# A Flamingo block on one core: new item orders at both ends, own PSUM banks for the last two tiles' second gate and up, and another order of the first loads

## The chip, the core and the metric

The kernel runs on one core of a Trainium2 chip. The metric is the device time of the whole program in microseconds. Three runs of the kernel before gave 140.95, 142.44 and 142.25 us (median 142.25). A core has five engines with an instruction stream each: PE (TensorE, matmuls and transposes), DVE (VectorE), ACT (ScalarE), POOL (GpSimd) and SP (SyncE, which here only starts DMAs). They run apart and wait for each other on semaphores.

## The reference

The input `x` is 32 sequences of 64 tokens with 128 features (2048 tokens), and so is the context `ctx`.

```python
# first half: gated cross attention, 16 heads of 8 features
h = layernorm(x)
q, k, v = h @ w_q.T, ctx @ w_k.T, ctx @ w_v.T
x = x + tanh(g_xattn) * (softmax(q k^T * 8**-0.5) v) @ w_o.T
# second half: gated mixture of 8 experts (64 features each), top 2, plus a shared one of 128
h = layernorm(x)
rw = softmax over the top 2 of (h @ Wr + expert_bias), zero elsewhere
y = sum_e rw[:, e] * ((silu(h @ Wg[e]) * (h @ Wu[e])) @ Wd[e])
y = y + (silu(h @ Sg) * (h @ Su)) @ Sd
x = x + tanh(g_ffn) * y
```

All experts are computed for every token; the router's weights set the unwanted ones to zero.

## The kernel before

The 2048 tokens are 16 tiles of 128 (two sequences each). Every tile passes through the same chain, and each step of it is an "item", a small function called with the tile's number `t`. The program lists the items of each engine in the order in which that engine runs them. An engine runs its list strictly in order, so an item that waits for a semaphore holds up everything behind it.

The items of a tile, in the order of the data:

- `load_context`, `load_x`, `load_ffn`: DMAs of the turned context and x of one tile (128 KB), of x in three batches (tiles 0 to 3, 4 to 9, 10 to 15) and of the expert weights in two parts. `ca` and `cb` are two blocks of constants; `cb` holds the identity for all transposes, the gates and the router's bias. The DMAs are started by SP and, three of them, by ACT.
- Attention: `projections` (PE) writes keys, values and queries into PSUM; `copy_keys`, `copy_queries`, `copy_values` (ACT) copy them out; `masked_keys` (POOL, for tile 0 DVE) spreads the keys over heads (`km`); `scores` (PE) writes `ps_s`; `maximum` and `shift` c=0, 1 (DVE) subtract the row maximum; `exponentials` (ACT), `probs_transposed` (PE), `copy_probs` (ACT), `weighted_values` (PE), `values_turned`, `inverse_denominators`, `divided_values` (`attn`) and `attention_output` (DVE), `output_projection` (PE), `first_residual` (DVE).
- Second norm: `second_stats`, `second_mean` (DVE), `second_inverse_root` (POOL), `second_norm` (ACT, `x2ln`), `second_norm_transposed` (PE, `X2T`), `copy_second_norm` (ACT, `x2h`) and `second_norm_rest` (DVE, `x2l`): two parts of a float32 number, so that the gate and up products are three fast passes each.
- Experts: the features are in two parts, f=0 (six experts, 384 columns) and f=1 (two experts and the shared one, 256 columns). `gate(t, f)` writes `ps_g`, `up(t, f)` writes `ps_u` (f=0 with the router's 8 columns behind it). `tanh` (ACT, `th`), `gated` (DVE, `sg`), `gated_up` (DVE, `hu`), then `weigh` (POOL, `hw`) multiplies by the router's weights `rw`; `products_transposed` (PE), `copy_products` (ACT, `hT`), `down` (PE, ten matmuls into `ps_o`), `second_residual` (DVE), and a store.
- Router: `router_logits`, `router_max`, `router_index` (DVE), `top_ratio` (ACT, `e21`), `top_share`, `top_picks`, `router_weights` (POOL). For the last tile they stand on DVE, as `last_denominator`, `last_share`, `last_second_share`, `last_picks`, `last_weights`, and `weigh(dve, 15, 0)` too.

PSUM has eight banks: four are `ps_s` (`s_banks[0..3]`; scores, transposed probabilities in 0 and 1, transposed products in 2 and 3), and one each `ps_g`, `ps_u`, `ps_qkv`, `ps_o`. So f=1 of the gate waits until DVE has read f=0 out of `ps_g` (`sg_done[0]`, line 770), and f=1 of up until `hu_ready[0]` (line 782).

The program has three parts. An opening, up to `scores(3)` and what goes with it; a loop over s = 4 to 12, one tile of attention and one of experts per turn; and an ending, written out, with the attention of tiles 13 to 15 and the experts of tiles 10 to 15. `down(t)` waits for `out_ready` of tile t-1, that is for DVE's `second_residual(t-1)`, since both use `Y2` in `ps_o`.

## Time and profile before

| | |
|---|---|
| runs | 140.95, 142.44, 142.25 us; median 142.25 |
| the profiled execution | 141.86 us, of which the span is 140.1 us |
| busy share of the span | PE 89%, DVE 82%, ACT 69%, POOL 67% |
| opening, to the first instruction of the loop on DVE | 0 to 28.5 us |
| loop, nine turns | 28.5 to 92.6 us, 7.1 us a turn |
| ending | 92.6 to 140.1 us, 47.5 us for what is some five turns of work |
| chain that ended last, by engine | PE 34%, DVE 22%, ACT 16%, POOL 12%, issue 9%, DMA 4% |
| granted TensorE clock | full (2.4 GHz), but for 3.4 us near the end at half (1.2 GHz) |

All times below are of this execution, in microseconds from the start of the span. A duration in the trace includes an engine's fixed latency at the end, which overlaps with the next instruction of the same engine: two instructions that stand one behind the other start some 0.05 to 0.1 us sooner than the sum of durations says.

### The profile page before, as it was taken

To read this page: it belongs to the slowest core of one execution; us is meant where nothing else is said; L and a number is where in the kernel's file an instruction comes from. 1 tells how busy PE (TensorE), PEld (TensorE's weight loads), DVE (VectorE), ACT (ScalarE), POOL (GpSimd) and SP (SyncE) were. 2 spreads that over 40 slices of the span, in tenths; PEclk is the share of its full clock that TensorE was granted. 3 is DMA by queue.
4 is the path that set the end of the run, shared out by engine and by line. 5 is a ranking of instruction groups with operands and counts; after the bars stand their busy time and mean duration, and the time that the engine had idled before them with its cause. 6 is when DMAs were issued, how large, how long until landed. Compare 5 with 4: busy or idle time off the path is not lost.

```text
span 140.1 us, 4392 instructions
## 1 busy us (share of the span) xinstructions
PE 124.1 (89%) x1512; PEld 106.1 (76%) x1512; DVE 114.4 (82%) x365; ACT 96.8 (69%) x278; POOL 94.2 (67%) x218
## 2 busy tenths in 40 slices
PE   7669679897999999999999999999998999792983
PEld 7557358776697979797979797969796878681962
DVE  3269999999898989898989897989997979846151
ACT  3259978868696979797878888887958494443320
POOL 1063534889796878997878879986489768883020
PEclk9999999999999999999999999999999999999689
DMA  4995010000002020102020201010000000000100
GB/s 126 244 407 181 5 37 7 0 2 5 0 2 61 0 61 0 56 7 59 0 61 0 56 5 56 7 59 0 23 0 26 0 19 0 19 5 2 37 19 19
DMA packets 5637, 5.86 MB, mean 42 GB/s; under 512 B 624, under 2 KB 4848, under 8 KB 5616
## 3 DMA queue, kind: packets, MB, share of 16 engines
q1 hardware_dynamic: 5184, 5.06, 11.5%
q10 hardware_dynamic: 432, 0.52, 1.5%
q8 instruction: 12, 0.20, 0.6%
q14 instruction: 9, 0.07, 0.2%
HBM read 4.54 MB, written 1.05 MB: 40 GB/s over the span
## 4 chain that ended last, share of the span: by engine, by line
PE 34%; DVE 22%; ACT 16%; POOL 12%; issue 9%; DMA 4%; ACTq 1%; DVEq 0%; POOLq 0%
PE ps_o L811 8%; DVE sg L580 5%; ACT hT L367 5%; DMA ctx<-ctx_x 4%; ACT pT L342 4%; ACT th L357 4%; DVE probs L520 4%; DVE row_max L513 3%; PE ps_o L748 3%; DVE attn L535 2%; PE ps_g L771 2%; POOL km L249 2%; PE ps_s L800 2%; PE ps_g L767 2%; PE ps_qkv L695 2%
## 5 line engine op out<-in xcount | busy, mean ns | idle before, releaser
L238 POOL TENSOR_TENSOR hw<-hu,rw 128x256 f32<-128x256 f32 (+1 forms) x31 | 22.6, 736 | 12.5 <-DVE rw L614 7.2
L811 PE MATMUL ps_o<-we,hT 128*128 128x128 f32 x160 | 21.2, 280 | 2.9 <-DVE x_all L618 2.5
L811 PEld LDWEIGHTS ps_o<-we,hT 128*128 128x128 f32 x160 | 20.2, 196 | 3.4 <-issue 3.4
L580 DVE SCALAR_TENSOR_TENSOR sg<-th,ps_g 128x384 f32<-128x384 f32 (+1 forms) x32 | 15.1, 473 | 8.7 <-ACT th L357 8.5
L336 ACT ACTIVATE probs<-probs,rstd 128x512 f32<-128x512 f32 x32 | 21.7, 717 | 0.3
L249 POOL TENSOR_TENSOR km<-kT,ca 128x512 f32<-128x512 f32 x15 | 15.6, 1042 | 7.4 <-ACT kT L311 7.4
L513 DVE TENSOR_REDUCE row_max<-ps_s 128x16 f32<-128x1024 f32 x16 | 19.4, 1211 | 1.2 <-PE ps_s L717 1.1
L520 DVE TENSOR_TENSOR probs<-ps_s,row_max 128x512 f32<-128x512 f32 x32 | 20.3, 667 | 0.1
L367 ACT COPY hT<-ps_s 128x384 f32<-128x384 f32 (+1 forms) x32 | 12.7, 435 | 8.5 <-PE ps_s L800 7.1
L357 ACT ACTIVATE th<-ps_g 128x384 f32<-128x384 f32 (+1 forms) x32 | 14.4, 451 | 5.2 <-PE ps_g L773 4.4
L342 ACT COPY pT<-ps_s 128x512 f32<-128x512 f32 x26 | 15.5, 597 | 1.4 <-PE ps_s L733 0.4
L733 PE MATMUL ps_s<-cb,probs 128*128 128x128 f32 x104 | 15.5, 273 | 0.8 <-ACT probs L336 0.8
L587 DVE TENSOR_TENSOR hu<-sg,ps_u 128x384 f32<-128x384 f32 (+1 forms) x32 | 15.2, 474 | 0.3
L771 PE MATMUL ps_g<-we_lo,x2h 128*128 128x384 f32 (+1 forms) x32 | 12.9, 404 | 0.9 <-DVE sg L580 0.7
L800 PE MATMUL ps_s<-cb,hw 128*128 128x128 f32 x80 | 13.0, 283 | 0.5 <-DVE hw L238 0.3
L453 POOL TENSOR_SCALAR pick<-cb,top_atf,top_p 128x8 f32<-128x8 f32 x30 | 12.0, 407 | 1.6
L733 PEld LDWEIGHTS ps_s<-cb,probs 128*128 128x128 f32 x104 | 12.1, 141 | 1.2 <-ACT probs L336 1.1
L326 ACT COPY vx<-ps_qkv 64x64 f32<-64x64 f32 x60 | 12.4, 206 | 0.5
L717 PE MATMUL ps_s<-km,qT 32*64 32x256 f32 x256 | 11.0, 399 | 1.1 <-POOL km L249 0.9
L771 PE MATMUL ps_u<-we_lo,x2h 128*128 128x392 f32 (+1 forms) x32 | 11.2, 350 | 0.1
L748 PE MATMUL ps_o<-pT,vx 128*32 128x64 f32 x512 | 10.5, 222 | 0.5 <-ACT pT L342 0.4
L800 PEld LDWEIGHTS ps_s<-cb,hw 128*128 128x128 f32 x80 | 9.6, 145 | 1.4 <-issue 0.8
(106 smaller groups left out, 307.8 us busy)
## 6 DMA issues: line engine op xcount, KB each, us to landing
ctx<-ctx_x SPq DMA_DIRECT2D x14, 128.0 KB, 2.3
out<-x_all SPq DMA_DIRECT2D x16, 64.0 KB, 1.5
x_all<-x SPq DMA_DIRECT2D x2, 384.0 KB, 7.4
we<-w_ffn SPq DMA_DIRECT2D x1, 576.0 KB, 7.6
we<-w_ffn SPq DMA_DIRECT2D x1, 388.0 KB, 6.3
ca<-consts_a SPq DMA_DIRECT2D x1, 258.0 KB, 3.3
ctx<-ctx_x ACTq DMA_DIRECT2D x2, 128.0 KB, 4.6
x_all<-x ACTq DMA_DIRECT2D x1, 256.0 KB, 5.6
```

The lines of the kernel that those rows point to most:

```text
L238: eng.tensor_tensor(hw[:, part[f]].rearrange("p (e f) -> p e f", f=FE), hu[:, part[f]].rearrange("p (e f) -> p e f", f=FE), rw[:, e0:e1].r ...
L336: act.activation(half, half, ACT.Exp, scale=rstd1[:, t:t + 1]).then_inc(probs_ready[c], 1)
L342: act.copy(pT[:, 4 * c:4 * c + 4, :], pT_bank(t, c).rearrange("p (c t) -> p c t", t=P)).then_inc(pT_copied[c], 1)
L357: act.activation(th[:, part[f]], ps_g[:, 0:width[f]], ACT.Tanh, scale=0.5).then_inc(th_ready[f], 1)
L367: act.copy(hT[:, chunks[f][0]:chunks[f][-1] + 1, :], hT_bank(f).rearrange("p (c t) -> p c t", t=P)).then_inc(hT_copied[f], 1)
L513: dve.tensor_reduce(row_max[:].rearrange("p (q h) -> p q h", h=4), ps_s[:, :, 0:4 * SEQ].rearrange("p q (h k) -> p q h k", k=SEQ), AX.X, A ...
L520: dve.tensor_tensor(probs[:, t % 2, heads, :].rearrange("p (q h) k -> p q h k", h=4), ps_s[:, 2 * c:2 * c + 2, 0:4 * SEQ].rearrange("p q ( ...
L580: dve.scalar_tensor_tensor(sg[:, part[f]], th[:, part[f]], 1.0, ps_g[:, 0:width[f]], ALU.add, ALU.mult).then_inc(sg_done[f], 1)
L733: mm = pe.transpose(pT_bank(t, c)[:, P * i:P * (i + 1)], probs[:, t % 2, h:h + 2, :].rearrange("p h k -> p (h k)"), ident)
L771: pe.matmul(out_cols, x2h[:], we_lo[:, cols], start=True, stop=False)
L800: mm = pe.transpose(hT_bank(f)[:, P * i:P * (i + 1)], hw[:, P * c:P * (c + 1)], ident)
L811: mm = pe.matmul(Y2, hT[:, c, :], we[:, E_D + P * c:E_D + P * (c + 1)], start=(c == 0), stop=(c == CHUNKS - 1))
```

## The change

The reference, the work and nearly all instructions stay. Four things change.

1. The first loads. `x` of tiles 0 to 3 moves from ACT's queue (second there) to SP's (second, behind `ca`). `cb` moves from SP's queue (second) to ACT's (third), and the context of tile 2 from SP's (third) to ACT's (fourth). The context of tile 1 becomes the second load of ACT's queue; it was the third.
2. For tiles 14 and 15 the second gate is written to `ps_qkv` and the second up to `s_banks[0]`, which by then are no longer needed for their own work. They wait for that instead of for the first gate and up to be read; `second_norm_transposed(15)` waits for `gated(14, 0)` instead of `gated(14, 1)`.
3. The lists of the opening are made anew on all engines but SP: `copy_values` and `round_weights` come earlier on ACT, `masked_keys(1)` and `first_inverse_roots(1)` earlier on POOL, `tile_stats` and `tile_mean` earlier on DVE, `projections(3)` earlier on PE. `masked_keys(4)` now follows the second `split_weights`.
4. The lists of the ending are made anew on all engines. The loop's own body is the same.

```diff
+        OWN = n_tiles - 2
+        def gate_bank(t, f):
+            return ps_qkv if f == 1 and t >= OWN else ps_g
+        def up_bank(t, f):
+            return s_banks[0] if f == 1 and t >= OWN else ps_u
...
             sp.dma_start(ca[:], consts_a).then_inc(consts_in[0], 16)
-            sp.dma_start(cb[:], consts_b).then_inc(consts_in[1], 16)
-            load_context(sp, 2)
+            load_x(sp, 0)
             load_ffn(0)
...
             load_context(act, 0)
-            load_x(act, 0)
             load_context(act, 1)
+            act.dma_start(cb[:], consts_b).then_inc(consts_in[1], 16)
+            load_context(act, 2)
...
-                    pe.wait_ge(sg_done[1], t)
+                    pe.wait_ge(sg_done[0 if t > OWN else 1], t)
                 pe.wait_ge(x2ln_ready, t + 1)
                 pe.transpose(X2T, x2ln[:], ident).then_inc(x2T_ready, 1)
...
                 if f == 0:
                     pe.wait_ge(x2l_ready, t + 1)
+                elif t < OWN:
+                    pe.wait_ge(sg_done[0], t + 1)
+                elif t == OWN:
+                    pe.wait_ge(vx_ready, n_tiles)
                 else:
-                    pe.wait_ge(sg_done[0], t + 1)
-                three_passes(ps_g, g_cols[f], g_ready[f])
+                    pe.wait_ge(sg_done[1], t)
+                three_passes(gate_bank(t, f), g_cols[f], g_ready[f])
...
                 if f == 0:
+                    pe.wait_ge(hu_ready[0 if t > OWN else 1], t)
+                    pe.wait_ge(x2l_ready, t + 1)
+                elif t < OWN:
+                    pe.wait_ge(hu_ready[0], t + 1)
+                elif t == OWN:
+                    pe.wait_ge(pT_copied[0], n_tiles)
+                else:
                     pe.wait_ge(hu_ready[1], t)
-                    pe.wait_ge(x2l_ready, t + 1)
-                else:
-                    pe.wait_ge(hu_ready[0], t + 1)
-                three_passes(ps_u, u_cols[f], u_ready[f])
+                three_passes(up_bank(t, f), u_cols[f], u_ready[f])
...
-            first_inverse_roots(0); masked_keys(pool, 1); masked_keys(pool, 2); split_weights(0)
-            masked_keys(pool, 3); second_inverse_root(0); masked_keys(pool, 4); split_weights(1)
-            second_inverse_root(1); top_share(0); first_inverse_roots(1); top_picks(0)
+            masked_keys(pool, 1); first_inverse_roots(0); masked_keys(pool, 2); split_weights(0)
+            masked_keys(pool, 3); second_inverse_root(0); first_inverse_roots(1); split_weights(1)
+            masked_keys(pool, 4); second_inverse_root(1); top_share(0); top_picks(0)
```

The new lists as instructions, at three places. The first is PE near the end of the program. Before, two transposes of `products_transposed(13, 1)`, `gate(15, 0)`, `down(13)` (the rows of `ps_o<-we,hT`), `products_transposed(14, 0)` and the start of `gate(15, 1)`:

```order
L800 MATMUL ps_s<-cb,hw 128x128 [waits hw_ready1,hT_copied1,shifted1]
L800 MATMUL ps_s<-cb,hw 128x128
L771 MATMUL ps_g<-we_lo,x2h 128x384 [waits x2l_ready]
L772 MATMUL ps_g<-we_hi,x2h 128x384
L773 MATMUL ps_g<-we_hi,x2l 128x384
L811 MATMUL ps_o<-we,hT 128x128 [waits out_ready,hT_copied0,x1_done,pv_turned]
L811 MATMUL ps_o<-we,hT 128x128 x2
L811 MATMUL ps_o<-we,hT 128x128 [waits hT_copied1]
L811 MATMUL ps_o<-we,hT 128x128
L800 MATMUL ps_s<-cb,hw 128x128 [waits hw_ready0,hT_copied0,shifted1]
L800 MATMUL ps_s<-cb,hw 128x128 x2
L771 MATMUL ps_g<-we_lo,x2h 128x256 [waits sg_done0]
```

And in the change, the same stretch with `gate(15, 0)`, `up(15, 0)`, `gate(15, 1)` and the start of `down(13)`:

```order
L781 MATMUL ps_g<-we_lo,x2h 128x384 [waits x2l_ready]
L782 MATMUL ps_g<-we_hi,x2h 128x384
L783 MATMUL ps_g<-we_hi,x2l 128x384
L781 MATMUL ps_u<-we_lo,x2h 128x392 [waits x2l_ready,hu_ready0]
L782 MATMUL ps_u<-we_hi,x2h 128x392
L783 MATMUL ps_u<-we_hi,x2l 128x392
L781 MATMUL ps_qkv<-we_lo,x2h 128x256 [waits sg_done1]
L782 MATMUL ps_qkv<-we_hi,x2h 128x256
L783 MATMUL ps_qkv<-we_hi,x2l 128x256
L829 MATMUL ps_o<-we,hT 128x128 [waits out_ready,hT_copied0,x1_done,pv_turned]
L829 MATMUL ps_o<-we,hT 128x128 x2
L829 MATMUL ps_o<-we,hT 128x128 [waits hT_copied1]
```

The second gate of tile 15 stood behind `down(13)` and two transposes and wrote `ps_g`; now it stands ahead of all of them and writes `ps_qkv`, and its wait is for the second gate of tile 14 to be read.

The second place is DVE over the same stretch: the first row is `router_logits(15)`, `x_all<-ps_o,g_half,x_all` is a `second_residual` (here of tiles 12 and 13), and `den2` begins the last router. Before:

```order
L567 TENSOR_TENSOR logits<-ps_u,cb 128x8 [waits u_ready0,rw_done]
L571 MAX top<-logits 128x8 [waits logits_done]
L575 MAX_INDEX top_at<-top,logits 128x8 [waits top_done]
L580 SCALAR_TENSOR_TENSOR sg<-th,ps_g 128x384 [waits th_ready0,hu_ready0]
L594 TENSOR_TENSOR den2<-e21,pows 128x1 [waits e21_ready,hw_ready1]
L587 TENSOR_TENSOR hu<-sg,ps_u 128x384 [waits sg_done0,u_ready0,hw_ready0]
L598 RECIPROCAL top_p<-den2 128x1 [waits den2_done]
L599 CAST top_atf<-top_at 128x8
L618 SCALAR_TENSOR_TENSOR x_all<-ps_o,g_half,x_all 128x128 [waits y2_ready] x2
L580 SCALAR_TENSOR_TENSOR sg<-th,ps_g 128x256 [waits th_ready1,hu_ready1]
L603 TENSOR_TENSOR top_p<-e21,top_p 128x1 [waits p1_done]
L587 TENSOR_TENSOR hu<-sg,ps_u 128x256 [waits sg_done1,u_ready1,hw_ready1]
```

In the change, from `second_residual(12)` on, with both parts of tile 14's and tile 15's gates:

```order
L627 SCALAR_TENSOR_TENSOR x_all<-ps_o,g_half,x_all 128x128 [waits y2_ready]
L571 TENSOR_TENSOR x2l<-ps_g,x2h 128x128 [waits x2h_ready]
L589 SCALAR_TENSOR_TENSOR sg<-th,ps_qkv 128x256 [waits th_ready1,hu_ready1]
L596 TENSOR_TENSOR hu<-sg,ps_s 128x256 [waits sg_done1,u_ready1,hw_ready1]
L576 TENSOR_TENSOR logits<-ps_u,cb 128x8 [waits u_ready0,rw_done]
L589 SCALAR_TENSOR_TENSOR sg<-th,ps_g 128x384 [waits th_ready0,hu_ready0]
L580 MAX top<-logits 128x8 [waits logits_done]
L589 SCALAR_TENSOR_TENSOR sg<-th,ps_qkv 128x256 [waits th_ready1,hu_ready1]
L584 MAX_INDEX top_at<-top,logits 128x8 [waits top_done]
L596 TENSOR_TENSOR hu<-sg,ps_u 128x384 [waits sg_done0,u_ready0,hw_ready0]
L603 TENSOR_TENSOR den2<-e21,pows 128x1 [waits e21_ready,hw_ready1]
L627 SCALAR_TENSOR_TENSOR x_all<-ps_o,g_half,x_all 128x128 [waits y2_ready]
```

`second_residual(12)`, on which `down(13)` waits, stood behind both f=0 products of tile 15; now it stands ahead of the second norm of tile 15. `second_residual(13)` stands behind `den2`, and both `gated` of tile 15 come before the first product with up.

The third place is ACT's start: its DMAs and its first copies (keys `kT`, queries `qT`, values `vx`). Before:

```order
L257 DMA ctx<-ctx_x 128x256
L252 DMA x_all<-x 128x512
L257 DMA ctx<-ctx_x 128x256
L292 ACT_TABLE_LOAD
L292 ACTIVATE wq<-ps_o 128x128 [waits wq_centred]
L311 COPY kT<-ps_g 128x128 [waits first_keys_ready,km_ready,vx_set]
L318 COPY qT<-ps_qkv 128x128 [waits qkv_ready]
L311 COPY kT<-ps_u 128x128 [waits qkv_ready,km_ready]
L326 COPY vx<-ps_qkv 64x8x8 x4
L297 ACTIVATE g_tanh<-cb 128x2 [waits consts_b_in]
L299 ACTIVATE g_half<-g_tanh 128x1 [waits tanh_done]
```

And in the change:

```order
L266 DMA ctx<-ctx_x 128x256 x2
L298 DMA cb<-consts_b 128x274
L266 DMA ctx<-ctx_x 128x256
L301 ACT_TABLE_LOAD
L301 ACTIVATE wq<-ps_o 128x128 [waits wq_centred]
L320 COPY kT<-ps_g 128x128 [waits first_keys_ready,km_ready,vx_set]
L327 COPY qT<-ps_qkv 128x128 [waits qkv_ready]
L335 COPY vx<-ps_qkv 64x8x8 x4
L320 COPY kT<-ps_u 128x128 [waits qkv_ready,km_ready]
L306 ACTIVATE g_tanh<-cb 128x2 [waits consts_b_in]
L308 ACTIVATE g_half<-g_tanh 128x1 [waits tanh_done]
```

`copy_values(0)` now precedes `copy_keys(1)`, and the keys of tile 2 precede the values of tile 1.

## Rows read from the trace of the kernel before

**Rows 1.** Busy time per stretch: start:end, length, engines, clock, DMA share, GB/s

```profile
72.00:79.00 7.00, 6.95 (x92) 6.13 (x92) 6.37 (x22) 5.70 (x17) 5.55 (x13) 1.00 0.09 23
121.00:127.00 6.00, 5.02 (x35) 4.09 (x33) 3.19 (x14) 3.03 (x9) 5.39 (x14) 1.00 0.01 3
127.00:131.00 4.00, 1.49 (x12) 1.52 (x13) 1.59 (x7) 0.51 (x2) 0.24 (x1) 0.96 0.06 18
131.00:134.50 3.50, 3.50 (x20) 3.50 (x19) 1.87 (x8) 1.24 (x3) 0.02 (x1) 0.56 0.07 19
```

**Rows 2.** Chain that ended last, from 128 us on: start, length, what

```profile
128.09 0.15 DVE den L594
128.30 0.56 DVE hu L587
...
129.00 0.26 DVE x_all L618
...
133.38 0.42 DVE hu L587
133.80 0.41 DVE pick L608 x2
...
134.44 0.57 DVE hw L238
...
137.77 0.35 DVE x_all L618
```

**Rows 3.** Timeline of the ending: start, length, engine, line, operation, idle before

```profile
100.18 0.69 PE L717 MATMUL ps_s<-km,qT 32*64 32x256 f32 x16
...
107.84 0.69 PE L717 MATMUL ps_s<-km,qT 32*64 32x256 f32 x16
...
120.15 0.44 PE L771 MATMUL ps_g<-we_lo,x2h 128*128 128x384 f32 x1
...
124.54 0.29 DVE L562 TENSOR_TENSOR x2l<-ps_g,x2h 128x128 fp32r<-128x128 f32 x1 [0.77 <-ACT x2h L353]
...
125.83 1.41 POOL L238 TENSOR_TENSOR hw<-hu,rw 128x384 f32<-128x384 f32 x2
...
126.22 0.42 PE L771 MATMUL ps_g<-we_lo,x2h 128*128 128x384 f32 x1
...
129.51 1.43 PE L811 MATMUL ps_o<-we,hT 128*128 128x128 f32 x10 [2.52 <-DVE x_all L618]
...
131.23 0.56 PE L771 MATMUL ps_g<-we_lo,x2h 128*128 128x256 f32 x1
```

**Rows 4.** DMA issues of the first loads: queue, size, us to landing

```profile
x_all<-x ACTq DMA_DIRECT2D x1, 256.0 KB, 5.6
cb<-consts_b SPq DMA_DIRECT2D x1, 137.0 KB, 4.7
```

**Rows 5.** Timeline, 6 to 29 us: the opening

```profile
6.73 0.87 DVE L496 BATCH_NORM_STATS2 st<-x_all 128x6 f32<-128x128 f32 x4 [0.22 <-DMA x_all<-x]
...
7.42 0.49 PE L695 MATMUL ps_u<-ctx,ca 128*128 128x128 f32 x2 [1.65 <-DMA ctx<-ctx_x]
...
9.08 1.23 DVE L513 TENSOR_REDUCE row_max<-ps_s 128x16 f32<-128x1024 f32 x1 [1.06 <-PE ps_s L717]
...
14.94 1.84 POOL L420 TENSOR_TENSOR we_lo<-we,we_hi 128x776 fp32r<-128x776 f32 x1 [1.07 <-ACT we_hi L303]
...
15.75 1.17 DVE L535 TENSOR_TENSOR attn<-pv,rden 128x128 f32<-128x128 f32 x1
...
18.55 1.28 DVE L520 TENSOR_TENSOR probs<-ps_s,row_max 128x512 f32<-128x512 f32 x2
...
20.54 0.69 PE L717 MATMUL ps_s<-km,qT 32*64 32x256 f32 x16 [0.87 <-POOL km L249]
...
28.47 0.42 DVE L580 SCALAR_TENSOR_TENSOR sg<-th,ps_g 128x256 f32<-128x256 f32 x1
```

**Rows 6.** Line 535 over the run: ns min/median/max, first and last start

```profile
L535 DVE TENSOR_TENSOR attn<-pv,rden x16: 282/293/1181, 15.8 to 118.8; 128x128 f32<-128x128 f32 x16
```

141 lines of the change are left out of this document (71 added, 70 removed).

## Prediction

> **What bounds the kernel now.** I read the busy time by stretches first. In a turn of the loop PE is busy 6.95 of 7.00 us and nothing else is as full; in the last 19 us that ends: PE has 5.02 of 6.00, then 1.49 of 4.00, then 3.50 of 3.50 at a granted clock of 0.56 [rows 1]. So the loop, which the change doesn't touch, is bound by PE's order, and the ending by handovers. The chain of waits says which: from 128 us on it runs over DVE's last products and the last router to `down(15)` and its residual [rows 2]. The timeline has the one large hole: `down(13)` starts at 129.51 after 2.52 us of idle PE, released by a `second_residual` [rows 3]. That is `second_residual(12)`, at 129.00 [rows 2]; its input, `down(12)`, had been ready since about 126, but on DVE it stands behind both f=0 products of tile 15, which wait for that tile's tanh. Behind `down(13)` on PE stands `gate(15, 1)`, which starts at 131.23, 5 us after `gate(15, 0)` at 126.22 [rows 3], although the two need the same input.
>
> Then the opening. PE waits 1.65 us for a context (tile 1's, third on ACT's queue) at 7.42; DVE can begin its statistics at 6.73 and the first maximum at 9.08 [rows 5]. Later `attn` of tile 0 takes 1.17 us from 15.75 [rows 5], where half of its kind take 0.29 [rows 6], and `scores(3)` starts at 20.54, after 0.87 us of waiting for POOL's keys of tile 3, though DVE was done with its shifts at 18.55 + 1.28 = 19.83 [rows 5].
>
> **Ending, from tile 14's gate on.** I follow the new lists by hand: an item starts when its engine is free and its inputs are there, durations as in the rows. Where the change arrives at `gate(14, 0)` I take 120.15, as before [rows 3] (the middle is below). The steps on PE: `gate(14, 1)` has its own bank and follows at 120.7; `up(14, 0)` 121.1; `down(12)` 121.6; `up(14, 1)` 122.7; the transpose of tile 15's norm 123.1, before about 123.8. POOL's `second_inverse_root(15)` is what it needs and doesn't come sooner, so this item gains 0.7 us. `x2l` of tile 15 then starts at 123.9 instead of 124.54 [rows 3]. Now `gate(15, 0)` starts at 124.2 instead of 126.22, since `down(12)` and `up(15, 0)` are no longer ahead of it; `up(15, 0)` 124.8; `gate(15, 1)` at 125.4 instead of 131.23 [rows 3], its wait for `gated(14, 1)` being over at 124.4; `down(13)` 125.7, since `second_residual(12)` is done at 123.3.
>
> POOL's part hardly moves: both `hw` of tile 14 take 1.41 us from 125.83 [rows 3], and I find 125.6 to 127.05. So `products_transposed(14, 0)` at 126.8 and (14, 1) at 127.1 find them there, `up(15, 1)` runs at 127.4 and is done at 128.0. On DVE: `gated(15, 0)` 125.7 (its tanh and, by its place, `router_logits(15)`, which waits for POOL's `rw` of tile 14 at 125.6), `gated(15, 1)` 126.6 (tanh of its own bank), `gated_up(15, 0)` 127.1, then den2, `second_residual(13)`, the two shares and the picks. From den2 to rw these are 0.15 for den2 and 0.41 for the two picks [rows 2], and some 0.8 for the others: 127.6 to 129.0. `gated_up(15, 1)` takes 0.42 [rows 2], so `weigh(dve, 15, 0)` starts at 129.4 where it was 134.44. From there to the end nothing changes: 140.1 - 134.44 = 5.66 us [rows 2], which gives an end at 135.0. The ending's last part gives 5.1 us. Of that, 2.5 are the hole ahead of `down(13)`, about 1.1 the stretch at half clock, and 1.5 the orders and banks.
>
> The half clock needs its own look. PE was busy 1.49 of the 4 us before it fell, and in the 3.5 us after it the clock was 0.56 [rows 1], the lower of its levels, 1.2 GHz. In the new order PE has no gap over 1 us until it waits for the last `weigh` at 129.1, so I expect full clock there. A last `down` at half clock would cost its share: ten matmuls 1.43 us at full clock, half as much again at the lower, with the five transposes 0.8 us.
>
> Bounds of this term: nothing beyond the 2.5 us hole, if the rest is taken by waits that I don't see; 5.5 at most, as POOL's `hw` of tile 14 can't be earlier. I take 4.3, since a replay with no unseen wait is a best case, but each step of it has its row.
>
> **Middle, 92.6 to 120 us.** Followed the same way, the lists here resemble the loop's. `scores(13)` and its maximum come 1.1 us sooner, but `scores(14)` and `scores(15)` now stand behind copies of products on ACT, and I find them at 100.8 and 108.6 instead of 100.18 and 107.84 [rows 3]. What stood behind them before (ups of tiles 11 and 12, `gated_up(11, 0)`) comes sooner in exchange, and at the transpose of tile 14's norm I am at 118.7 to 119.1, before 119.1. I take nothing; from -0.7 to +1.5, the upper end being twice the delay of `scores(15)`.
>
> **Opening.** The queues first. On ACT's, 384 KB stood ahead of tile 1's context and that of tile 0; now only 128 KB. x took 5.6 us to land as second on that queue and `cb` 4.7 us as second on SP's [rows 4]. By the bytes ahead of each on its queue, I estimate tile 1's context at 5.4, `cb` (third on ACT's) at 6.8, x at 7.1 and tile 2's context at 7.4. `scores(0)` then runs at 6.9, and DVE, which has its statistics first, starts 0.4 us later than 6.73 and goes on into the first maximum without a wait: 8.45 instead of 9.08 [rows 5]. The gain is 0.6 us; had x landed as before it would be 1.05; if it is 1 us later there is none.
>
> Then two waits. `we_lo` runs on POOL from 14.94 for 1.84 us, and `attn`, started at 15.75, ends 0.14 after it: 1.17 us instead of 0.29 [rows 5, 6]. With `round_weights(0)` ahead of the first copies of probabilities, `we_lo` runs from 12.6 to 14.4, and `attn` at 15.2: 0.9 us are saved. And the keys of tile 3 are masked by 18.0, ahead of the shifts: 0.65 us. Against it, the new place of `masked_keys(4)` behind the second `split_weights` puts a long POOL operation beside `attn` of tile 2, as one stood before, and tile 1's norm a little later: 0.2 us lost. Sum: 0.6 + 0.9 + 0.65 - 0.2 = 2.0 us sooner into the loop. The loop's turns depend on their own chain, so this shift is kept. Bounds: 2.6 with the loads at their best, 0.6 with only the loads if new collisions take the rest. I take 1.6, their middle.
>
> The Trainium skill states this collision (SBUF — State Buffer, "two separate sides"): POOL and DVE share a pair of ports, and of two instructions that want it one blocks for the whole length of the other. The trace agrees for `attn`, whose end follows that of `we_lo` by 0.14 us. By that rule the 0.9 us is not a gain of order but of chance: any `attn` may meet another POOL operation, and the sum would then be 5.0 in place of 5.9.
>
> **Sum.** 4.3 + 0 + 1.6 = 5.9 us. Against the profiled execution's 141.86 us that is 136.0. Its median stands 0.4 above it, at 142.25; I keep 136.0.
>
> **The rivals.**
> 1. The opening's gain is lost, the ending's kept: `attn` of tiles 0 to 3 meets `km` or `we_lo` elsewhere (each up to 0.9 us), or x lands 1 us late. For: 1.18 us at worst in sixteen [rows 6], and DVE has no slack there. 141.86 - 4.3 + 0.5 = 138.1.
> 2. The ending gives only its hole: the clock falls all the same, or the last router's items, now on the path ahead of `gated_up(15, 1)`, wait for `e21` or POOL's `hw` of tile 14. 141.86 - 2.5 - 1.0 = 138.4, or with rival 1, 140.
> 3. No change: the hole moves, e.g. DVE stands in `second_norm_rest(15)` for x2h while `gated(14, 1)` is ready, and PE waits in turn for it; and the middle costs 1.5. About 141.5. Against: all steps up to 125 are within 0.7 us of old ones.
> 4. Slower: PE's clock falls in the ending for long. There PE is busy 5.02 of 6.00 us [rows 1], less than in the loop. `gate(15, 1)`'s first matmul took 0.56 us in the slow stretch where the same on 384 columns took 0.42 at full clock [rows 3]; the work there goes at some two thirds of the speed, so each us of slow clock costs about 0.35. With 25 us of it, from tile 12 on, 8.7 us: 144.7. It decides from 17 us on. Against: before, only 3.5 us were slow, after a gap that is gone.
>
> On the clock, the Trainium skill (TensorE: Matmul & The Clock Gate, "HAM oscillation") has it that gaps in PE's work bring it down. The trace agrees with the direction: the fall came behind the hole of 2.52 us.
>
> **How the numbers follow.** Forecast 0.62, from 134.0 to 137.4 by the terms' bounds (4.3 + 0.8, 1.6 + 1.0; and 3.5 with 1.0). Rival 1 0.15, rival 2 0.13, rival 3 0.07, rival 4 0.03. The range 133.8 to 138.9 holds the forecast and most of rivals 1 and 2. A change of under 1% can't be told from none here (140.8 to 143.7): faster 0.89, same 0.07, slower 0.04.
>
> **What would show each step.** In the changed profile: the first maximum at about 8.5; `attn` of tile 0 under 0.4 us; `scores(3)` at about 18.5 with no wait for km; the first `sg` of the loop at 26.5 to 27; 7.1 us a turn; `gate(15, 1)` within 1.5 us of `gate(15, 0)`, no PE gap over 1 us ahead of `down(13)`, full clock to the end; from the loop's end to the end of the span 43 us in place of 47.5. I am wrong if `second_residual(12)` still ends after `gated(15, 0)`, or if the loop's turns lengthen.

## The result and the profile after

Four executions of the changed kernel took 134.93 to 135.20 us, median 135.15; the kernel before, on the same chip, had a median of 141.67. The ratio is 0.954, with an interval of 0.947 to 0.960: 4.6% faster. Executions that took over 1.5% longer than the fastest of the same kernel are left out of this and every other ratio and group below. The profiled execution took 135.20 us, its span is 133.4. The prediction, 136.0 with a range from 133.8 to 138.9, holds it.

Busy time by stretches, the same columns as [rows 1]:

```profile
121.00:127.00 6.00, 5.66 (x45) 5.31 (x45) 4.40 (x20) 3.79 (x11) 4.09 (x11) 1.00 0.04 12
127.00:131.00 4.00, 3.29 (x25) 2.62 (x24) 1.55 (x6) 0.75 (x2) 0.77 (x1) 1.00 0.12 33
131.00:134.50 3.50, 0.06 (x1) 0.00 (x0) 0.35 (x1) 0.00 (x0) 0.00 (x0) 1.00 0.07 19
```

PE is busy 3.29 us of the stretch from 127 to 131 where it was 1.49, and the granted clock is 1.00 to the end. (These are the same times and not the same work, which ends 6.7 us sooner here; the steps below compare the same work.) The timeline of the ending, for the steps of [rows 3]: `scores(14)` and `scores(15)`, `gate(14, 0)`, `x2l` of tile 15, `gate(15, 0)`, `gate(15, 1)`, both `hw` of tile 14 on POOL, `down(13)`, `second_residual(13)` and `down(14)`:

```profile
99.73 0.69 PE L727 MATMUL ps_s<-km,qT 32*64 32x256 f32 x16
...
107.40 0.69 PE L727 MATMUL ps_s<-km,qT 32*64 32x256 f32 x16
...
118.55 0.44 PE L781 MATMUL ps_g<-we_lo,x2h 128*128 128x384 f32 x1
...
122.52 0.29 DVE L571 TENSOR_TENSOR x2l<-ps_g,x2h 128x128 fp32r<-128x128 f32 x1 [0.80 <-ACT x2h L362]
...
122.88 0.43 PE L781 MATMUL ps_g<-we_lo,x2h 128*128 128x384 f32 x1
...
124.02 0.28 PE L781 MATMUL ps_qkv<-we_lo,x2h 128*128 128x256 f32 x1
...
124.17 1.41 POOL L247 TENSOR_TENSOR hw<-hu,rw 128x384 f32<-128x384 f32 x2
...
124.38 1.28 PE L829 MATMUL ps_o<-we,hT 128*128 128x128 f32 x10
...
126.16 0.35 DVE L627 SCALAR_TENSOR_TENSOR x_all<-ps_o,g_half,x_all 128x128 f32<-128x128 f32 x1
...
126.76 1.35 PE L829 MATMUL ps_o<-we,hT 128*128 128x128 f32 x10 [0.20 <-ACT hT L376]
```

`gate(15, 1)` stands 1.14 us behind `gate(15, 0)`, where it was 5.01; `down(13)` follows without a wait where 2.52 us stood. The chain that ended last, the pieces that answer [rows 2]:

```profile
126.09 0.15 DVE den L603
...
127.77 0.56 DVE hw L247
...
131.09 0.35 DVE x_all L627
```

The last `weigh` starts at 127.77 instead of 134.44, 6.67 us sooner, and from there to the end of the span it is 5.6 us, as before.

The opening, for [rows 5]: first PE's `projections(1)` and DVE's statistics, `scores(0)` with its wait, the first maximum, `projections(2)`, then `attn` of tile 0, `scores(3)` and the first `sg` of the loop:

```profile
6.51 0.49 PE L705 MATMUL ps_u<-ctx,ca 128*128 128x128 f32 x2 [0.53 <-DMA ctx<-ctx_x]
6.64 0.87 DVE L505 BATCH_NORM_STATS2 st<-x_all 128x6 f32<-128x128 f32 x4
...
8.01 0.69 PE L727 MATMUL ps_s<-km,qT 32*64 32x256 f32 x16 [0.57 <-DMA cb<-consts_b]
...
8.80 1.22 DVE L522 TENSOR_REDUCE row_max<-ps_s 128x16 f32<-128x1024 f32 x1 [0.89 <-PE ps_s L727]
9.02 0.49 PE L705 MATMUL ps_qkv<-ctx,ca 128*128 128x128 f32 x2 [0.32 <-DMA ctx<-ctx_x]
...
16.05 0.29 DVE L544 TENSOR_TENSOR attn<-pv,rden 128x128 f32<-128x128 f32 x1
...
19.35 0.69 PE L727 MATMUL ps_s<-km,qT 32*64 32x256 f32 x16
...
27.46 0.42 DVE L589 SCALAR_TENSOR_TENSOR sg<-th,ps_g 128x256 f32<-128x256 f32 x1
```

`attn` takes 0.29 us instead of 1.17 and `scores(3)` doesn't wait for keys. The loop begins 1.0 us sooner, its second turn 1.4 (34.69 for 36.06), and the turns behind the first keep their 7.1 us. What is gained within the first turn is in another `attn`, that of tile 3, which lies on the chain that ended last in both traces. Before, and in the change:

```profile
32.47 1.18 DVE L535 TENSOR_TENSOR attn<-pv,rden 128x128 f32<-128x128 f32 x1
...
31.54 0.73 DVE L544 TENSOR_TENSOR attn<-pv,rden 128x128 f32<-128x128 f32 x1
```

Each ends 0.14 or 0.15 us behind the `km` that POOL writes beside it (until 33.50 and 32.13). It takes 1.15 to 1.18 us in the traces of every version below with the old lists of the opening, and 0.71 to 0.74 in those of every version with new ones.

**Where the 6.67 us are.** To the loop's last turn (its `sg` at 84.40, before 85.77) 1.37; from there to `gate(14, 0)` (118.55 for 120.15) 0.23; from there to the last `weigh` 5.07.

### The profile page after: what moved, and what is told of

Read it like the earlier page. It is cut to its first block, busy times and chain, and to the rows that moved or that the text cites. A ratio compares the mean times of both kernels' runs of the same rounds, so it can differ in the third digit from the quotient of the medians.

```text
span 133.4 us, 4392 instructions
## 1 busy us (share of the span) xinstructions
PE 122.7 (92%) x1512; PEld 105.1 (79%) x1512; DVE 112.8 (85%) x365; ACT 97.4 (73%) x278; POOL 93.8 (70%) x218
## 4 chain that ended last, share of the span: by engine, by line
PE 36%; DVE 24%; ACT 22%; issue 9%; DMA 5%; ACTq 1%; DVEq 0%
PE ps_o L829 7%; DVE sg L589 6%; ACT hT L376 6%; ACT pT L351 5%; DMA ctx<-ctx_x 5%; ACT th L366 5%; PE ps_o L758 4%; ACT probs L345 4%; DVE row_max L522 3%; DVE probs L529 3%; PE ps_qkv L705 3%; PE ps_g L777 3%; PE ps_s L743 3%; PE ps_g L781 3%; PE ps_g L783 2%
## 5 line engine op out<-in xcount | busy, mean ns | idle before, releaser
L829 PE MATMUL ps_o<-we,hT 128*128 128x128 f32 x160 | 20.6, 275 | 0.6 <-ACT hT L376 0.6
L589 DVE SCALAR_TENSOR_TENSOR sg<-th,ps_g 128x384 f32<-128x384 f32 (+1 forms) x30 | 14.3, 478 | 6.0 <-ACT th L366 5.7
L366 ACT ACTIVATE th<-ps_g 128x384 f32<-128x384 f32 (+1 forms) x30 | 13.6, 453 | 3.8 <-PE ps_g L783 3.1
L596 DVE TENSOR_TENSOR hu<-sg,ps_u 128x384 f32<-128x384 f32 (+1 forms) x30 | 14.5, 482 | 0.4 <-issue 0.2
L320 ACT COPY kT<-ps_qkv 128x128 f32<-128x128 f32 x14 | 3.7, 267 | 12.2 <-PE ps_qkv L711 12.1
L818 PE MATMUL ps_s<-cb,hw 128*128 128x128 f32 x80 | 12.2, 273 | 0.4 <-DVE hw L247 0.4
L781 PE MATMUL ps_g<-we_lo,x2h 128*128 128x384 f32 (+1 forms) x30 | 12.0, 399 | 0.3
L758 PEld LDWEIGHTS ps_o<-pT,vx 128*32 128x32 f32 x512 | 7.9, 109 | 3.6 <-DVE x_all L558 1.3
```

Of the source, the lines that this page charges most:

```text
L366: act.activation(th[:, part[f]], gate_bank(t, f)[:, 0:width[f]], ACT.Tanh, scale=0.5).then_inc(th_ready[f], 1)
L589: dve.scalar_tensor_tensor(sg[:, part[f]], th[:, part[f]], 1.0, gate_bank(t, f)[:, 0:width[f]], ALU.add, ALU.mult).then_inc(sg_done[f], 1)
L758: mm = pe.matmul(PV[32 * quad:32 * quad + 32, b, c, :, :], vx[:, t % 2, QUADS * b + quad, c, :], pT[:, 2 * quad + c, cols].rearrange("p (k ...
L781: pe.matmul(out_cols, x2h[:], we_lo[:, cols], start=True, stop=False)
L829: mm = pe.matmul(Y2, hT[:, c, :], we[:, E_D + P * c:E_D + P * (c + 1)], start=(c == 0), stop=(c == CHUNKS - 1))
```

## The experiments

Each ratio is to the kernel before on the same chip. The mean granted clock of every execution is recorded too, and it parts those of the kernel before: of 60 that ran beside the experiments, 22 had 0.997 or more, with a median of 141.07 us, and 38 had 0.985 to 0.988, with a median of 142.34. So I also give medians at full clock, against 141.07.

**The ending alone, the opening alone.** The kernel before with the new lists of the ending and the own banks; the kernel before with the new loads and the new lists of the opening.

```diff
+            return ps_qkv if f == 1 and t >= OWN else ps_g
...
+            return s_banks[0] if f == 1 and t >= OWN else ps_u
...
-            gated(14, 1); second_norm_rest(15); gated_up(14, 1); router_logits(15); router_max(15); router_index(15)
+            gated_up(14, 0); router_index(14); second_residual(12); second_norm_rest(15); gated(14, 1)
...
```

> The kernel before with the new ending alone (lists of the ending and the own banks), loads and opening as before. Theory (two independent gains): the loop starts and ends where it did before (first loop product on DVE at about 28.5 us, end of the loop at 92.6), and the ending takes 42.2 us in place of 47.5: 5.3 us faster, ratio about 0.963. Rival (the new ending profits only from what the new opening leaves behind, such as statistics made earlier): 3 us or less.

> The kernel before with the new loads and the new lists of the opening alone; ending and banks as before. Theory (two independent gains): the loop starts about 1.0 us sooner and leaves its first turn 1.35 us sooner, and all of it reaches the end: ratio about 0.990. Rival (the ending of before waits on something that doesn't move): no change, 0.997 to 1.003.

Measured: ending 136.60 us, 0.962 (0.957 to 0.968), at full clock 136.51; opening 140.29 us, 0.989 (0.983 to 0.996), at full clock 139.8 (two executions). At full clock they give 4.6 and 1.3 us, together 5.9; the changed kernel, run again beside later experiments, is at 135.29, 5.8 below. So the two ends add up within 0.1 us. (The 5.3 us of the theory for the ending were reckoned from the two traces, of which only the one before has a stretch at half clock; it costs 0.7 there, as shown below.)

> The changed kernel once more, on the chip of the runs beside it, to have its opening and its time for comparison. Both theories: about 135.15 us, ratio 0.954; the first maximum on VectorE within 0.5 us of 8.80.

Measured: 135.29 us (135.25 to 135.54), ratio 0.956 (0.949 to 0.962). Its first maximum stood at 9.39 us, 0.6 later than in the first profile: the landing of the loads differs that much from one execution to the next.

**Only `second_residual(12)` sooner**, in the kernel before:

```diff
-            gated(14, 1); second_norm_rest(15); gated_up(14, 1); router_logits(15); router_max(15); router_index(15)
-            gated(15, 0); last_denominator(15); gated_up(15, 0); last_share(15); second_residual(12)
+            gated(14, 1); second_norm_rest(15); gated_up(14, 1); second_residual(12); router_logits(15); router_max(15); router_index(15)
+            gated(15, 0); last_denominator(15); gated_up(15, 0); last_share(15)
```

> The kernel before with one item moved on VectorE: second_residual(12) ahead of router_logits(15) instead of behind last_share(15). Theory (the hole of 2.5 us in front of down(13) is the largest single cost of the old ending, and the half clock follows from it): the hole goes, the clock stays full, the last weigh on VectorE starts at about 131.2 in place of 134.4, 3.2 us faster, ratio 0.977. Rival (the tail is bound by the last router's items and not by PE's order): at most 1 us faster.

Measured: 138.59 us, 0.977 (0.968 to 0.985); at full clock 138.19. Its timeline, with the residual, `down(13)` and the last `weigh`:

```profile
126.28 0.35 DVE L618 SCALAR_TENSOR_TENSOR x_all<-ps_o,g_half,x_all 128x128 f32<-128x128 f32 x1 [0.59 <-PE ps_o L811]
...
127.35 1.28 PE L811 MATMUL ps_o<-we,hT 128*128 128x128 f32 x10
...
131.53 0.56 DVE L238 TENSOR_TENSOR hw<-hu,rw 128x384 f32<-128x384 f32 x1
```

`down(13)` has no wait. At full clock this one move gives 2.9 us: the hole that [rows 3] show, and a little of what stood behind it.

**The hole filled instead of closed**: ten pairs of matmuls on zeros ahead of `down(13)`.

```diff
-            up(15, 0); products_transposed(13, 1); gate(15, 0); down(13); products_transposed(14, 0); gate(15, 1)
+            up(15, 0); products_transposed(13, 1); gate(15, 0); keep_warm(10, s_banks[1]); down(13); products_transposed(14, 0); gate(15, 1)
```

> The kernel before with ten matmuls of zeros (some 2.2 us, into a bank that is free) between gate(15, 0) and down(13), so that TensorE is busy in the hole but down(13) starts as late as before. Theory (the stretch at half clock behind the hole costs 1.1 us of its own, on the path): the clock stays full to the end and the kernel is 1.1 us faster, ratio 0.992; second_residual(12) still ends at about 129.2. Rival (the half clock is hidden behind other waits, or comes all the same): no change.

Measured: 141.20 us, 0.996 (0.992 to 0.999). The filling, `down(13)` and the last `weigh` in the timeline, and the busy time of the stretch in which the clock had been 0.56 [rows 1]:

```profile
126.60 2.39 PE L684 MATMUL ps_s<-zeros 128*128 128x128 f32 x20
...
129.29 1.35 PE L811 MATMUL ps_o<-we,hT 128*128 128x128 f32 x10 [0.29 <-DVE x_all L618]
...
133.54 0.56 DVE L238 TENSOR_TENSOR hw<-hu,rw 128x384 f32<-128x384 f32 x1
```

```profile
131.00:134.50 3.50, 2.29 (x21) 2.13 (x19) 2.33 (x9) 1.03 (x3) 0.91 (x1) 1.00 0.07 19
```

From `down(13)` to the last `weigh` it is 4.25 us here, 4.93 in the trace before (129.51 to 134.44): the half clock had cost 0.68 us there, not 1.1. It isn't always that little. An execution of another kernel with the old ending (the loads alone, below) has the lower clock from half a microsecond into `down(13)` on, granted 0.82 on average from 127 to 131, and takes 5.49 us for the same piece:

```profile
129.13 2.06 PE L811 MATMUL ps_o<-we,hT 128*128 128x128 f32 x10 [2.52 <-DVE x_all L618]
...
134.62 0.56 DVE L238 TENSOR_TENSOR hw<-hu,rw 128x384 f32<-128x384 f32 x1
```

That is 1.24 us, the distance between the two groups of the kernel before (1.27). With the filling, eight of ten executions had the full clock, and these had a median of 141.1, as the kernel before at full clock: filling keeps the clock more often and gives nothing besides.

**The new order with the old banks.** The changed kernel with f=1 of the last two tiles' gate and up in `ps_g` and `ps_u` again; the waits follow, and `gated(14, 1)` and its tanh must precede tile 15's norm.

```diff
-        OWN = n_tiles - 2
+        OWN = n_tiles
...
-            copy_products(12, 1); top_ratio(14); second_norm(15); tanh(14, 1); copy_second_norm(15)
+            copy_products(12, 1); top_ratio(14); tanh(14, 1); second_norm(15); copy_second_norm(15)
...
-            gated_up(14, 0); router_index(14); second_residual(12); second_norm_rest(15); gated(14, 1)
-            gated_up(14, 1); router_logits(15); gated(15, 0); router_max(15); gated(15, 1); router_index(15)
+            gated_up(14, 0); router_index(14); second_residual(12); gated(14, 1)
+            second_norm_rest(15); gated_up(14, 1); router_logits(15); gated(15, 0); router_max(15); gated(15, 1); router_index(15)
```

> The changed kernel with the second gate and up of tiles 14 and 15 back in ps_g and ps_u, with the waits of before; the lists are those of the change, but gated(14, 1) ahead of second_norm_rest(15) and tanh(14, 1) ahead of second_norm(15), without which it would stand still. Theory (the banks are worth more than half of what the ending gains beyond the hole and the half clock, that is of 1.9 us): gate(14, 1) waits 0.8 us for gated(14, 0), gate(15, 1) 0.9 us for gated(15, 0) and up(15, 1) for gated_up(15, 0); 1.0 to 1.9 us slower than the changed kernel. Rival (the last items on VectorE are the bound and the banks only shift waits of TensorE): 0.5 us slower or less.

Measured: 138.20 us (138.14 to 138.44), 0.977 (0.970 to 0.983), 2.9 us above the changed kernel, more than either theory gave. The second gates of tiles 14 and 15, the last tanh, the last `weigh`:

```profile
120.61 0.39 PE L781 MATMUL ps_g<-we_lo,x2h 128*128 128x256 f32 x1 [1.25 <-DVE sg L589]
...
126.88 0.39 PE L781 MATMUL ps_g<-we_lo,x2h 128*128 128x256 f32 x1 [0.83 <-DVE sg L589]
...
127.53 0.38 ACT L366 ACTIVATE th<-ps_g 128x256 f32<-128x256 f32 x1 [1.50 <-PE ps_g L783]
...
130.72 0.55 DVE L247 TENSOR_TENSOR hw<-hu,rw 128x384 f32<-128x384 f32 x1
```

Both second gates wait for DVE to read the first, 1.25 and 0.83 us, and each wait is handed on: the gate of tile 14 is 1.44 us late, that of tile 15 2.86, the last `weigh` 2.95. This kernel has the new opening too, worth 1.3 us at full clock, so the ending's new order without own banks (and with the two places that the old banks force) gives 141.07 - 1.3 - 138.20 = 1.6 us, less than the 2.9 of the single move of `second_residual(12)`. This order needs the banks; whether another order could do without them isn't shown.

**Loads alone, lists alone**, each in the kernel before:

```diff
             sp.dma_start(ca[:], consts_a).then_inc(consts_in[0], 16)
-            sp.dma_start(cb[:], consts_b).then_inc(consts_in[1], 16)
-            load_context(sp, 2)
+            load_x(sp, 0)
...
```

```diff
-            copy_values(1); exponentials(0, 0); exponentials(0, 1); copy_keys(2); copy_queries(2); copy_probs(0, 0)
-            copy_probs(0, 1); round_weights(0); exponentials(1, 0); exponentials(1, 1); copy_values(2)
+            copy_keys(2); copy_values(1); exponentials(0, 0); exponentials(0, 1); round_weights(0); copy_probs(0, 0)
+            copy_queries(2); copy_probs(0, 1); exponentials(1, 0); copy_values(2); exponentials(1, 1)
...
```

> The kernel before with the new order of the first loads and the old lists everywhere. Before, the first maximum started at 9.08 us and the loop's first product (sg) at 28.47. In the two profiles of the changed kernel the first maximum started at 8.80 and 9.39, in that with the new opening at 8.61, so the loads by themselves are worth between nothing and 0.5 us. Theory (the loads give little, the lists the rest): first maximum at 8.6 to 9.1, attn of tile 0 at 1.17 us, scores(3) waits for POOL's keys, loop's first sg at 28.0 to 28.5, ratio 0.998 (0.3 us). Rival (the loads give what the prediction said, 0.6 us or more, and the lists lose some of theirs): ratio 0.994, sg at 27.7 or sooner. Second rival: copies in the old order on ACT (keys of tile 1 ahead of the values of tile 0) now meet data that is there sooner, and the gain is nil: ratio 1.000.

> The kernel before with the new lists of the opening on all engines and the old order of the first loads; old ending. Opening as a whole gave 1.55 us (ratio 0.9891). Theory: of that the lists carry 1.0 to 1.3 us by two places, attn of tile 0 at 0.29 instead of 1.17 us and no wait of scores(3) for POOL's keys of tile 3; the distance from the first maximum to the loop's first sg falls from 19.39 us to 18.4 or less; ratio 0.992 (1.1 us). Rival: lists and loads need each other (with the old loads tile 1's projections are late, and the values of tile 0 are copied ahead of keys that could go first), then attn of tile 0 is long all the same or stands later, the distance stays above 19 us, and the ratio is 0.998 or more.

Measured: loads 141.57 us, 0.998 (0.994 to 1.002), at full clock 140.85; lists 139.93 us, 0.989 (0.985 to 0.993), at full clock 139.70. The loads are worth 0.2 us, which the interval can't tell from none (in their trace the first maximum and the loop's first `sg` both stand 0.34 us sooner, at 8.74 and 28.13); the lists 1.4. The timeline with the lists alone, first maximum, `attn`, `scores(3)` and `sg`:

```profile
9.19 1.22 DVE L513 TENSOR_REDUCE row_max<-ps_s 128x16 f32<-128x1024 f32 x1 [1.15 <-PE ps_s L717]
...
16.31 0.29 DVE L535 TENSOR_TENSOR attn<-pv,rden 128x128 f32<-128x128 f32 x1
...
19.61 0.69 PE L717 MATMUL ps_s<-km,qT 32*64 32x256 f32 x16
...
27.54 0.42 DVE L580 SCALAR_TENSOR_TENSOR sg<-th,ps_g 128x256 f32<-128x256 f32 x1
```

The loop begins at 27.54 with a first maximum at 9.19, and at 27.46 in the changed kernel with one at 8.80: of 0.39 us there, 0.08 arrive. The first exponentials start 2.04 or 2.05 us behind the first maximum in the three traces with the old lists (kernel before, loads alone, `round_weights(0)` alone) and 2.05 to 2.29 us behind it in the four with the change's, so there something else can hold them, by up to 0.25 us. What the loads are worth under the new lists isn't shown: between the two traces of the changed kernel the first maximum itself moved by 0.6 us, and the loop's first `sg` by 0.34.

**`round_weights(0)` ahead of the copied probabilities**, alone, in the kernel before:

```diff
-            copy_values(1); exponentials(0, 0); exponentials(0, 1); copy_keys(2); copy_queries(2); copy_probs(0, 0)
-            copy_probs(0, 1); round_weights(0); exponentials(1, 0); exponentials(1, 1); copy_values(2)
+            copy_values(1); exponentials(0, 0); exponentials(0, 1); copy_keys(2); copy_queries(2); round_weights(0)
+            copy_probs(0, 0); copy_probs(0, 1); exponentials(1, 0); exponentials(1, 1); copy_values(2)
```

> The kernel before with one item moved on ScalarE: round_weights(0) ahead of copy_probs(0, 0) and (0, 1), as in the change. Theory (attn of tile 0 stood still because we_lo held the port it needs): GpSimd's we_lo starts about 1.3 us sooner and ends before attn starts; attn of tile 0 takes 0.3 us instead of 1.17; the copies of probabilities come 0.8 us later, so weighted_values(0) does too, and the two nearly cancel: the loop starts 0 to 0.4 us sooner. Rival (attn waited for something else): attn of tile 0 still takes over 0.8 us, and the loop starts 0.5 us or more later.

Measured: 141.84 us, 1.000 (0.995 to 1.005): no difference that could be measured. `we_lo`, `weighted_values(0)` and `attn` in its timeline:

```profile
13.70 1.84 POOL L420 TENSOR_TENSOR we_lo<-we,we_hi 128x776 fp32r<-128x776 f32 x1
14.65 0.65 PE L748 MATMUL ps_o<-pT,vx 128*32 128x64 f32 x32 [0.71 <-ACT pT L342]
...
16.13 0.29 DVE L535 TENSOR_TENSOR attn<-pv,rden 128x128 f32<-128x128 f32 x1
```

`attn` is down to 0.29 us, since `we_lo` is over at 15.54. But the cast to `we_hi` now stands on ACT ahead of the copied probabilities, and `weighted_values(0)` comes 5.69 us behind the first maximum (8.96) where it came 5.19 behind (14.27 - 9.08). Of the 0.9 us about 0.4 is left: the loop's first `sg` stands at 27.98 instead of 28.47, and 0.12 of that came with the first maximum.

**`cb` ahead of tile 1's context**, in the changed kernel, with `scores(0)` ahead of `projections(1)`; then the same with less filling ahead of `scores(1)`; then the same with two more edits on ACT and PE.

```diff
             load_context(act, 0)
-            load_context(act, 1)
             act.dma_start(cb[:], consts_b).then_inc(consts_in[1], 16)
+            load_context(act, 1)
...
-            projections(0); projections(1); pe.wait_ge(consts_in[1], 16); scores(0); projections(2)
-            keep_warm(5, ps_o); scores(1); probs_transposed(0, 0); probs_transposed(0, 1); keep_warm(3, ps_o)
+            projections(0); pe.wait_ge(consts_in[1], 16); scores(0); projections(1); projections(2)
+            keep_warm(1, ps_o); scores(1); probs_transposed(0, 0); probs_transposed(0, 1); keep_warm(4, ps_o)
...
-            copy_keys(0); copy_queries(0); copy_values(0); copy_keys(1); gate_factors(); copy_queries(1)
-            copy_keys(2); copy_values(1); exponentials(0, 0); exponentials(0, 1); round_weights(0); copy_probs(0, 0)
-            copy_queries(2); copy_probs(0, 1); exponentials(1, 0); copy_values(2); exponentials(1, 1)
+            copy_keys(0); copy_queries(0); copy_values(0); copy_keys(1); copy_queries(1)
+            copy_values(1); exponentials(0, 0); copy_keys(2); exponentials(0, 1); round_weights(0); copy_probs(0, 0)
+            copy_queries(2); copy_probs(0, 1); gate_factors(); exponentials(1, 0); copy_values(2); exponentials(1, 1)
```

This is the third version. The first had `keep_warm` of 5 and 3, as the changed kernel, and `gate_factors` in its old place, the second 1 and 7; all have POOL's `first_inverse_roots(0)` ahead of `masked_keys(1)`.

> The changed kernel with another opening: cb second on ScalarE's queue and the context of tile 1 third; scores(0) ahead of projections(1) on TensorE; first_inverse_roots(0) ahead of masked_keys(1) on GpSimd; copy_values(1) and exponentials(0, 0) ahead of copy_keys(2) on ScalarE. Theory (in the changed kernel cb, landing at 8.0 instead of my 6.8, is what the first scores wait for, and the opening is a chain from there): cb lands by about 6.9, the first maximum starts at about 8.0 instead of 8.8, 0.6 to 0.8 us faster than the changed kernel. Rival (the first 8 us are bound by the bytes of all loads, the next one is late instead): no difference of more than 0.3 us.

> The changed kernel with cb as the second load of ACT's queue, scores(0) ahead of projections(1), and four of the five filling matmul pairs that stood ahead of scores(1) moved behind probs_transposed(0, 1). With all five in front, scores(1) started at 13.47 us in an execution with half clock there, and at 11.41 in the changed kernel. Theory (the filling matmuls took back the 0.4 us by which the first maximum came sooner): first maximum at 8.4, scores(1) at 11.2 or sooner, second maximum at 11.9 instead of about 12.1, loop's first sg at 27.1 instead of 27.46, ratio to the kernel before 0.951 against 0.9536 to 0.9555 of the changed kernel. Rival (tile 1's context, now third on its queue, sets scores(1) through POOL's keys of tile 1): second maximum at 12.0 or later and no gain, ratio 0.954 to 0.957. Second rival: with less filling PE's clock stands lower in part of the opening: slower, ratio above 0.957.

Measured: 135.38 us (0.956) and 135.56 us (0.956, 0.951 to 0.960), no gain over the changed kernel's 135.29, where my theory had 0.6 to 0.8 us for the first version and about 0.4 for the second. In the second, the first two maxima and `weighted_values(0)`:

```profile
8.09 1.19 DVE L522 TENSOR_REDUCE row_max<-ps_s 128x16 f32<-128x1024 f32 x1
...
11.67 1.22 DVE L522 TENSOR_REDUCE row_max<-ps_s 128x16 f32<-128x1024 f32 x1 [0.46 <-PE ps_s L727]
...
14.79 0.65 PE L758 MATMUL ps_o<-pT,vx 128*32 128x64 f32 x32
```

The starts that my theory wanted came (8.09 for 8.4, `scores(1)` at 10.88 for 11.2, 11.67 for 11.9) and the time didn't: the maxima came 0.7 and 0.5 us sooner than in the changed kernel, and `weighted_values(0)` 0.2 us later. The chain of waits in the first trace of the changed kernel says what lies between:

```profile
2.12 6.86 DMA ctx<-ctx_x
...
10.05 0.27 ACT kT L320
...
11.09 1.33 ACT probs L345 x2
12.43 0.31 ACT we_hi L312
...
13.18 0.59 ACT pT L351
...
14.57 0.69 PE ps_o L758 x32
```

It doesn't run over the first maximum at all, but over tile 2's context (landed at 8.98) and ACT: the keys of tile 2, the values of tile 1, both exponentials, the cast, the copies. Where this chain enters differs from trace to trace: in the second one of the changed kernel over `cb` and `scores(0)`, behind which `projections(2)` stands, and with the opening alone or the lists alone over POOL, which now has `masked_keys(1)` ahead of the first inverse roots. None of these four has the first maximum in it, and all have ACT's row from the exponentials on. In the second version ACT was busy from 9.35 to 14.4, and PE's filling lasted to 14.79. The third version takes 0.45 us from that row of work and three pairs from the filling:

> The last version with cb ahead and less filling, and two more edits: the two small activations of the gates (0.45 us on ACT from 9.52, before the copies that the first probabilities wait for) move behind copy_probs(0, 1), and three of the seven filling matmul pairs behind probs_transposed(0, 1) go. In the last version the second maximum began 0.5 us sooner than in the changed kernel (11.67 against 12.20) and nothing was gained; ACT there was busy from 9.35 to 14.4 without a gap, and PE's filling ended at 14.79, 0.4 us after the copied probabilities. Theory (with the new lists ACT's order and the filling, no longer the loads, bound the opening): weighted_values(0) starts at 14.0 to 14.2 instead of 14.57 (changed kernel) and 14.79 (last version), loop's first sg at 27.1 or sooner against 27.46 and 27.68, ratio 0.950 to 0.952 against 0.9536 to 0.9557. Rival (something behind it binds, as we_lo on POOL ahead of attn of tile 0): weighted_values(0) is sooner but attn of tile 0 is long (over 0.5 us) or no sooner, ratio 0.954 to 0.956. Second rival (clock): less filling and a stretch at the lower clock in the opening, over 136 us.

Measured: 135.01 us (134.69 to 135.59), ratio 0.952 (0.946 to 0.957). `weighted_values(0)`, `attn` and the loop's first `sg`:

```profile
14.10 0.65 PE L758 MATMUL ps_o<-pT,vx 128*32 128x64 f32 x32 [0.35 <-ACT pT L351]
...
15.58 0.29 DVE L544 TENSOR_TENSOR attn<-pv,rden 128x128 f32<-128x128 f32 x1
...
26.98 0.42 DVE L589 SCALAR_TENSOR_TENSOR sg<-th,ps_g 128x256 f32<-128x256 f32 x1
```

Each stands about 0.5 us ahead of the changed kernel's in its first trace, as the theory had it, and the first `sg` 0.8 ahead of the second trace's (27.80). The intervals overlap, so the 0.3 us between the medians is not shown by the times, only made likely by the traces. Its median is the lowest of all versions.

## Why the prediction was right, and where it was off

**What bounded the ending** was read rightly. `second_residual(12)` moved alone gives 2.9 us at full clock, and the two ends run apart give what they give together.

**The ending's steps** came as followed. From `gate(14, 0)` to the last `weigh` I found 9.25 us (120.15 to 129.4); it took 9.22. `gate(15, 1)` was to start 1.2 us behind `gate(15, 0)` and did so after 1.14; `down(13)` without a wait; POOL's `hw` of tile 14 at 5.45 us behind `gate(14, 0)`, measured 5.62. The gain of 5.07 was my 5.1, and I had taken 4.3, to allow for waits that I didn't see. There were none: single steps were off by up to 0.3 us (`gate(15, 0)` 4.33 us behind `gate(14, 0)` for 4.05, `down(13)` 5.83 for 5.55), and DVE's last items made it up. This discount is the miss of the total: 0.8 us here, 0.2 in the middle, and 0.2 the other way in the opening make 6.67 of the 5.9 foretold, and 141.86 - 6.67 is the 135.2 measured. That the sum started from an execution with the half clock in it was chance: from one without, the same steps have 0.7 us less to give, and at full clock the two kernels are 5.8 us apart.

**The split of those 5.1** was off. I had 2.5 for the hole, 1.1 for the half clock, 1.5 for orders and banks. In this pair of traces the half clock cost 0.68, so orders and banks gave 1.9. The order and the banks can't be priced as a sum: without the banks the order gives 1.6 us at full clock, with them 4.6, and the earlier residual alone 2.9. Rival 2 (only the hole) is excluded by this, rival 3 (the hole moves) by `down(13)` without a wait, rival 4 by a granted clock of 1.00 throughout. The row of 1.43 us that I read as ten matmuls at full clock ends in the slow stretch; at full clock they take 1.28 to 1.35 us.

**The middle** was taken at nothing, and gave 0.2 us. `scores(14)` and `scores(15)` stand at 99.73 and 107.40. I expected them 0.6 and 0.8 us later than before at an unmoved start of the ending; they are 0.45 sooner in a kernel whose loop is 1.37 sooner, so relative to it 0.9 later, about as forecast, and the delay was paid back by `gate(14, 0)`, as forecast too.

**The bounds** weren't added up cleanly. With the loads at their best my own terms give 2.4 us for the opening, not 2.6, whose middle with 0.6 would be 1.5; and the 134.0 to 137.4 of the forecast left out the middle's -0.7 to +1.5 and used 3.5 to 5.1 for an ending that I had bounded by 2.5 and 5.5. The result lies inside either way.

**The opening** failed in its terms. Of the 2.0 us followed, 1.0 had come by the loop's first `sg`: it stands at 27.46, outside the 26.5 to 27 that I named as a sign, and `scores(3)` at 19.35 instead of 18.5. Another 0.36 us came in the first turn from `attn` of tile 3 (1.18 to 0.73 us), which none of my terms had. That their sum, 1.4, is close to the 1.6 that I took is luck.
- "The gain is 0.6 us" for the loads: their bytes ahead on the queue gave `cb` at 6.8 and tile 2's context at 7.4. `scores(0)` waited for `cb` until 8.01, and the context landed at 8.98. Tile 1's context came at about 6.5 for 5.4, and x at 6.3 for 7.1, sooner than I had it. The first maximum came 0.28 sooner, and loads alone give 0.2 us. The step that failed is the estimate of landings by bytes on the own queue. The DMA engines were busy 0.89 to 1.06 of every microsecond from 3 to 9, so the loads of both queues, the weights' among them, had to share them; that this sets each landing is argued, not shown.
- "`attn` at 15.2: 0.9 us are saved." `attn` did shrink from 1.17 to 0.29, but started at 16.05. I had priced what `round_weights(0)` stops delaying and not what it now stands in front of: a cast of 0.82 us ahead of the copied probabilities. Alone this move nets 0.4 us. That breaks my own rule of pricing a moved step on each side.
- `masked_keys(3)` was right: no wait, and `scores(3)` 10.55 us behind the first maximum instead of 11.46.
- What I didn't see are `copy_keys(2)` ahead of the first exponentials, for which ACT stood 1.47 us in the first trace, and `masked_keys(1)` ahead of the first inverse roots, for which the exponentials waited 0.26 us with the lists alone. By the exponentials' distance from the first maximum they cost 0 to 0.25 us, depending on which load is late.

Rival 1 (the opening's gain is lost) didn't come about: of its two reasons, x wasn't late, and `attn` met POOL's operations for less time than before.

The collision of `attn` with `we_lo` is shown by the run in which only `round_weights(0)` moves: 0.29 us instead of 1.17, once `we_lo` has ended before it. The Trainium skill (SBUF — State Buffer, "two separate sides") has the loser blocked for the whole length of the other's instruction; the trace agrees: every `attn` above that was long ends 0.14 or 0.15 us behind the POOL operation beside it. What I drew from it, that another `attn` might meet another POOL operation and undo the gain, went the other way: `attn` of tile 2 takes 0.56 us beside the second `we_lo` where it had taken 0.75, that of tile 3 gains 0.45, and none in the changed kernel takes over 0.75 us, where before three took 0.94 to 1.18.

## What to carry to other kernels

When an order is made anew, price each moved item twice: what it no longer delays, and what now stands behind it on its own engine; the second was missing here and ate half of a gain. At the end of a kernel, look for a short read of a shared accumulator that is queued behind later products, and for banks that have become free: one moved residual gave 2% by itself, and the new order gave less than that until it had the two banks. Before speeding up a load, follow the chain of waits past the first use of it, since another load may stand in the next engine's list; and take more than one trace of an opening, since here the chain came in at three different places. Look also where in the trace a gain arose: a quarter of the opening's came from an instruction that no term had.
